# Transposing attention probabilities with small on-chip copies and VectorE in place of TensorE, in an fp32 attention and channel-mix kernel

## What was changed

In turns 0 to 14 TensorE no longer transposes the probabilities. The sync engine issues 16 copies from SBUF to SBUF per turn, which move each 32 x 32 square of `probs` (rows of 128 bytes) to where its transpose belongs. One VectorE transpose of 128 x 1,280 then turns every square in place, into `pT` in SBUF. `pT_hi` is copied from there by ScalarE in one instruction, and the low part is split: 768 columns on VectorE, 512 on GpSimd. The attention of b is run in turn b+1, between the transposes of x and the keys, with its `weigh`, its GpSimd addition and its store put off likewise. The last turn keeps the transposes on TensorE. Banks of PSUM are dealt out anew, and the waits that guarded the old ones go or move. ScalarE now copies x before it rectifies the keys and makes the mixes' high parts before those of t and v. VectorE has a new order as well.

```diff
+    SQ = 32
+    NB = P // SQ
+    LOWER_FROM = 768
...
-    KEY_BANK = (5, 6)
-    PROB_BANK = (7, 0, 1)
-    GATE_BANK = (2, 5)
-    T_BANK = (6, 3)
-    V_BANK = (4, 2)
-    FFN_BANK = (5, 7)
-    ATTN_BANK = (3, 6)
+    ATTN_BANK = (5, 6)
+    KEY_BANK = (7, 0)
+    GATE_BANK = (1, 2)
+    T_BANK = (3, 4)
+    V_BANK = (5, 6)
+    FFN_BANK = (1, 7)
     ATTN_ORDER = (3, 2, 1, 0)
-    LAST_ATTN_BANK = {3: 6, 2: 3, 1: 4, 0: 2}
+    PROB_BANK = (3, 4, 5)
+    LAST_ATTN_BANK = {3: 6, 2: 0, 1: 2, 0: 5}
...
-        neg_max, row_sum, inv_sum = sb("neg_max", [P, NT]), sb("row_sum", [P, NT]), sb("inv_sum", [P, NT])
+        neg_max, row_sum = sb("neg_max", [P, NT]), sb("row_sum", [P, NT])
+        inv_sum = [sb(f"inv_sum{n}", [P, NT]) for n in range(2)]
...
-        raw = {n: sb(f"raw_{n}", [P, NC, D]) for n in ("q", "k", "v", "kf", "r", "vf")}
+        raw_attn, raw_mix = sb("raw_attn", [P, 3, NC, D]), sb("raw_mix", [P, 3, NC, D])
+        raw = {n: raw_attn[:, i, :, :] for i, n in enumerate(("q", "k", "v"))}
+        raw.update({n: raw_mix[:, i, :, :] for i, n in enumerate(("kf", "r", "vf"))})
+        squares = raw_attn[:, :, :, :].rearrange("p n c o -> p (n c o)")[:, 0:PROB_COLS].rearrange("p (n a k) -> p n a k", a=NB, k=SQ)
+        pT = raw_mix[:, :, :, :].rearrange("p n c o -> p (n c o)")[:, 0:PROB_COLS]
...
+            def move_squares(b):
+                sp.wait_ge(exp_ready, 4 * b + 4)
+                if b > 0:
+                    sp.wait_ge(pT_made, b)
+                by_part = probs[:, :].rearrange("p (n g k) -> p n g k", g=NB, k=SQ)
+                for a in range(NB):
+                    for g in range(NB):
+                        sp.dma_start(squares[g * SQ:(g + 1) * SQ, :, a, :],
+                                     by_part[a * SQ:(a + 1) * SQ, :, g, :]).then_inc(squares_moved, 16)
+            def store(b):
+                sp.wait_ge(y_ready, 2 * b + 2)
+                sp.dma_start(out_v[b], x_all[:, b, :, :]).then_inc(y_stored, 16)
             for b in range(B - 1):
...
-                sp.wait_ge(y_ready, 2 * b + 2)
-                sp.dma_start(out_v[b], x_all[:, b, :, :]).then_inc(y_stored, 16)
+                move_squares(b)
+                if b > 0:
+                    store(b - 1)
+            store(B - 2)
...
             def transpose_x(b):
                 pe.wait_ge(xn_ready, 4 * b + 4)
-                if b > 0:
-                    pe.wait_ge(attn_added, 4 * b - 4)
-                    pe.wait_ge(v_lo_ready, 2 * b - 1)
...
             def project_t(b):
+                pe.wait_ge(xT_copied, 2 * b + 2)
...
-                if b == 0:
-                    pe.wait_ge(xT_copied, NC)
-                else:
-                    pe.wait_ge(relu_ready, 2 * b)
...
             def project_v(b):
+                if b == 0:
+                    pe.wait_ge(w_lo_ready, ATTN_W_AT["m"])
+                elif b > 1:
+                    pe.wait_ge(attn_added, 4 * b - 4)
                 for i in range(NT):
-                    if i == 2 and b > 0:
-                        pe.wait_ge(tanh_ready, 2 * b - 1)
...
-                    if i == 1:
-                        pe.wait_ge(v_lo_ready, 2 * b + 2)
+                    if b == 0 and i == 1:
+                        pe.wait_ge(w_lo_ready, ATTN_W_AT["v"])
+                        pe.wait_ge(w_whole_ready, MIX_W_AT["vf"])
+                    if b > 0 and i == 2:
+                        pe.wait_ge(ffn_gated, 2 * b - 1)
...
-                    pe.wait_ge(attn_added, 4 * b)
...
+                    if o == 1:
+                        pe.wait_ge(exp_ready, 4 * b + 1)
...
             def transpose_probs(b):
-                if b == 0:
-                    pe.wait_ge(w_whole_ready, MIX_W_AT["vf"])
                 pe.wait_ge(exp_ready, 4 * b + 4)
+                pe.wait_ge(attn_added, 4 * b)
...
+                pe.wait_ge(exp_ready, 4 * b + 4)
                 for i in range(NT):
-                    if i == 2:
-                        pe.wait_ge(relu_ready, 2 * b + 1)
...
+                pe.wait_ge(relu_ready, 2 * b + 2)
                 for i in range(NT):
-                    if i == 2:
-                        pe.wait_ge(pT_lo_ready, 3 * b + 1)
...
             def attention(b):
-                pe.wait_ge(pT_lo_ready, 3 * b + 3)
-                pe.wait_ge(t_lo_ready, min(2 * b + 4, 2 * B))
+                if b < B - 1:
+                    pe.wait_ge(pT_lo_ready, b + 1)
+                    pe.wait_ge(pT_rest_ready, b + 1)
+                else:
+                    pe.wait_ge(pT_lo_ready, b + 3)
+                pe.wait_ge(v_lo_ready, min(2 * b + 4, 2 * B))
...
+                if b > 0:
+                    attention(b - 1)
                 keys(b)
-                transpose_probs(b)
+                if not following:
+                    transpose_probs(b)
...
-                attention(b)
+            attention(B - 1)
         @block.scalar
         def _(sc):
...
             def exps(b):
+                if b > 0:
+                    sc.wait_ge(squares_moved, 16 * NB * NB * b)
...
             for b in range(B):
...
+                if following:
+                    for o in range(NC):
+                        copy_x(b + 1, o)
...
-                    if following:
-                        copy_x(b + 1, o)
-                for g, (lo, hi) in enumerate(PROB_GROUPS):
-                    sc.wait_ge(pT_ready, 3 * b + g + 1)
-                    nc.scalar.activation(pT_hi[:, lo:hi], psum[:, PROB_BANK[g], 0:hi - lo], ACT.Copy).then_inc(pT_hi_ready, 1)
...
+                if not following:
+                    for g, (lo, hi) in enumerate(PROB_GROUPS):
+                        sc.wait_ge(pT_ready, g + 1)
+                        nc.scalar.activation(pT_hi[:, lo:hi], psum[:, PROB_BANK[g], 0:hi - lo], ACT.Copy).then_inc(pT_hi_ready, 1)
...
-                    upper_t(b + 1)
-                    upper_v(b + 1)
...
-                if b + 2 < B:
-                    normalise(b + 2)
+                    upper_t(b + 1)
+                    if b + 2 < B:
+                        normalise(b + 2)
+                    upper_v(b + 1)
+                    sc.wait_ge(pT_made, b + 1)
+                    if b > 0:
+                        sc.wait_ge(attn_ready, 2 * b)
+                    nc.scalar.activation(pT_hi[:, :], pT[:, :], ACT.Copy).then_inc(pT_hi_ready, 1)
         @block.vector
         def _(dv):
...
+            def transpose_squares(b):
+                dv.wait_ge(squares_moved, 16 * NB * NB * (b + 1))
+                if b == 0:
+                    dv.wait_ge(mix_w_lo_ready, MIX_W_AT["vf"])
+                else:
+                    dv.wait_ge(pT_hi_ready, b)
+                    dv.wait_ge(pT_rest_ready, b)
+                nc.vector.transpose(pT[:, :], squares[:, :, :, :]).then_inc(pT_made, 1)
             def weigh(b):
+                dv.wait_ge(inv_ready, b + 1)
...
-                    nc.vector.scalar_tensor_tensor(out=x_all[:, b, i, :], in0=attn_tile(b, i), scalar=inv_sum[:, i:i + 1],
+                    nc.vector.scalar_tensor_tensor(out=x_all[:, b, i, :], in0=attn_tile(b, i), scalar=inv_sum[b % 2][:, i:i + 1],
                                                    in1=x_all[:, b, i, :], op0=ALU.mult, op1=ALU.add).then_inc(attn_added, 1)
             for b in range(B):
...
-                if b + 2 < B:
-                    statistics(b + 2)
                 dv.wait_ge(exp_ready, 4 * b + 4)
-                nc.vector.reciprocal(inv_sum[:, :], row_sum[:, :]).then_inc(inv_ready, 1)
+                nc.vector.reciprocal(inv_sum[b % 2][:, :], row_sum[:, :]).then_inc(inv_ready, 1)
...
+                if b > 0:
+                    weigh(b - 1)
+                if following:
                     difference(b + 1)
-                for g, (lo, hi) in enumerate(PROB_GROUPS):
-                    dv.wait_ge(pT_hi_ready, 3 * b + g + 1)
-                    nc.vector.tensor_tensor(pT_lo[:, lo:hi], psum[:, PROB_BANK[g], 0:hi - lo], f32(pT_hi[:, lo:hi]),
-                                            ALU.subtract).then_inc(pT_lo_ready, 1)
-                if following:
...
+                    if b + 2 < B:
+                        statistics(b + 2)
                     lower_t(b + 1)
+                    transpose_squares(b)
                     lower_v(b + 1)
+                    dv.wait_ge(pT_hi_ready, b + 1)
+                    nc.vector.tensor_tensor(pT_lo[:, 0:LOWER_FROM], pT[:, 0:LOWER_FROM], f32(pT_hi[:, 0:LOWER_FROM]),
+                                            ALU.subtract).then_inc(pT_lo_ready, 1)
+                else:
+                    for g, (lo, hi) in enumerate(PROB_GROUPS):
+                        dv.wait_ge(pT_hi_ready, B + g)
+                        nc.vector.tensor_tensor(pT_lo[:, lo:hi], psum[:, PROB_BANK[g], 0:hi - lo], f32(pT_hi[:, lo:hi]),
+                                                ALU.subtract).then_inc(pT_lo_ready, 1)
...
-                if not following:
-                    for h in range(2):
```

(38 more changed lines are left out.)

## The program it belongs to

```python
xn = layernorm(x)                                    # (16, 512, 256)
k, q, v = (einsum('bsi,oi->bso', xn, W) + b for W, b in ((Wk, bk), (Wq, bq), (Wv, bv)))
scores = where(causal, einsum('bqd,bkd->bqk', q, k) * 256 ** -0.5, -inf)
attention = einsum('bqk,bkd->bqd', softmax(scores), v)
x_prev = concatenate([zeros, xn[:, :-1]], axis=1)
r = sigmoid((mu_r * xn + (1 - mu_r) * x_prev) @ W_r.T)
k_act = square(relu((mu_k * xn + (1 - mu_k) * x_prev) @ W_k.T))
out = x + attention + r * (k_act @ W_v.T)
```

## Baseline

| quantity | value |
|---|---|
| median of 3 runs | 397.52 us (397.37 to 398.16) |
| time of the profiled execution | 397.87 us |
| its span in the trace | 396.0 us |
| TensorE matmul busy (PE) | 385.0 us, 97% |
| VectorE busy (DVE) | 303.4 us, 77% |
| ScalarE busy (ACT) | 255.6 us, 65% |
| GpSimd busy (POOL) | 238.9 us, 60% |
| chain that ended last | PE 93%, ACT 3%, DMA 2% |

### Its profile

The page is one execution under the profiler, slowest core; times in us unless marked ns, Lnnn a source line. Parts: engine busy times, 40 slices in busy tenths (PEclk is TensorE's granted clock), DMA queues, the critical chain, the costliest instruction groups (busy, mean ns, idle before and its releaser), DMA issues.

```text
span 396.0 us, 7244 instructions
## 1 busy us (share of the span) xinstructions
PE 385.0 (97%) x2692; PEld 358.9 (91%) x2692; DVE 303.4 (77%) x625; ACT 255.6 (65%) x577; POOL 238.9 (60%) x179
## 2 busy tenths in 40 slices
PE   5799999999999999999999999999999999999996
PEld 4678999999899999999999999999989999998986
DVE  2897879787787978778797877879787797976744
ACT  4489567485866748486574848757485874748360
POOL 6359555577655567755556775555776555674650
PEclk9699999999999999999999999999999999999999
DMA  7400030300303020030302103030110301010011
GB/s 227 145 2 1 2 106 2 92 17 2 107 2 106 2 74 34 1 108 2 106 2 60 48 1 108 2 106 2 52 55 1 108 2 53 2 41 14 1 55 53
DMA packets 18786, 18.81 MB, mean 47 GB/s; under 512 B 832, under 2 KB 18752, under 8 KB 18752
## 3 DMA queue, kind: packets, MB, share of 16 engines
q1 hardware_dynamic: 18048, 17.83, 14.5%
q10 hardware_dynamic: 544, 0.52, 0.4%
q0 software_dynamic: 160, 0.01, 0.2%
HBM read 9.97 MB, written 8.39 MB: 46 GB/s over the span
## 4 chain that ended last, share of the span: by engine, by line
PE 93%; ACT 3%; DMA 2%; POOLq 1%; DVE 0%; POOL 0%; issue 0%; DVEq 0%
PE psum L192 28%; PE psum L194 27%; PE psum L193 27%; PE psum L308 4%; PE psum L208 4%; DMA bias<-in_L_attn_bk 2%; PE psum L281 2%; PE psum L251 1%; POOLq L44 1%; ACT xn L395 0%; ACT pT_hi L463 0%; ACT mixr_hi L402 0%; ACT xT L379 0%; ACT v_hi L413 0%; POOL bias L629 0%
## 5 line engine op out<-in xcount | busy, mean ns | idle before, releaser
L445 ACT ACTIVATE probs<-psum,neg_max 128x512 f32<-128x512 f32 (+1 forms) x64 | 33.4, 528 | 80.7 <-DVE neg_max L578 80.7
L660 POOL TENSOR_TENSOR mixk_lo<-mixk,mixk_hi 128x1024 fp32r<-128x1024 f32 x16 | 38.6, 2415 | 63.5 <-ACT mixk_hi L402 63.5
L695 POOL TENSOR_TENSOR act_lo<-act,act_hi 128x512 fp32r<-128x512 f32 x32 | 49.8, 1576 | 6.6 <-ACT act_hi L466 6.6
L654 POOL TENSOR_TENSOR rstd<-var_eps,neg_half 128x4 f32<-128x4 f32 x16 | 16.3, 1019 | 58.8 <-DVE var_eps L497 58.8
L586 DVE SCALAR_TENSOR_TENSOR x_all<-psum,inv_sum,x_all 128x256 f32<-128x256 f32 x64 | 28.1, 480 | 28.5 <-PE psum L194 26.6
L194 PE MATMUL psum<-v_hi,pT_lo 128*128 128x256 f32 x160 | 45.3, 283 | 0.0
L192 PE MATMUL psum<-v_hi,pT_hi 128*128 128x256 f32 x160 | 45.3, 283 | 0.0
L193 PE MATMUL psum<-v_lo,pT_hi 128*128 128x256 f32 x160 | 45.3, 283 | 0.0
L691 POOL TENSOR_TENSOR act<-relu 128x512 f32<-128x512 f32 x32 | 39.4, 1250 | 8.4 <-ACT relu L452 8.4
L505 DVE SCALAR_TENSOR_TENSOR x_lo<-xT,x_hi 128x512 fp32r<-128x512 f32 x30 | 20.8, 693 | 28.5 <-ACT x_hi L382 28.5
L660 POOL TENSOR_TENSOR mixr_lo<-mixr,mixr_hi 128x1024 fp32r<-128x1024 f32 x16 | 38.5, 2405 | 0.0
(11 more groups left out here) (121 smaller groups left out, 1314.7 us busy)
## 6 DMA issues: line engine op xcount, KB each, us to landing
x_all<-in_L_attn_x SPq DMA_DIRECT2D x15, 512.0 KB, 4.7
out<-x_all SPq DMA_DIRECT2D x15, 512.0 KB, 3.2
x_all<-in_L_attn_x SPq DMA_DIRECT2D x2, 256.0 KB, 4.6
out<-x_all SPq DMA_DIRECT2D x4, 128.0 KB, 1.7
raw_q<-in_L_attn_Wq ACTq DMA_DIRECT2D x1, 256.0 KB, 4.5
raw_k<-in_L_attn_Wk ACTq DMA_DIRECT2D x1, 256.0 KB, 5.4
raw_kf<-in_L_ffn_W_k SPq DMA_DIRECT2D x1, 256.0 KB, 5.8
raw_v<-in_L_attn_Wv SPq DMA_DIRECT2D x1, 256.0 KB, 6.4
```

The source lines that it names most:

```text
L445: nc.scalar.activation(probs[:, PROB_AT[i]:PROB_AT[i] + (i + 1) * P], score_tile(i, (i + 1) * P), ACT.Exp, bias=neg_max[:, i:i + 1], accum ...
L654: nc.gpsimd.tensor_tensor(rstd[:, :], var_eps[:, :], neg_half[:, :], ALU.pow).then_inc(rstd_ready, 1)
L660: nc.gpsimd.tensor_tensor(lo[:, :, :], whole[:, :, :], f32(hi[:, :, :]), ALU.subtract).then_inc(lo_ready, 1)
L695: nc.gpsimd.tensor_tensor(act_lo[:, o, :], act[:, o, :], f32(act_hi[:, o, :]), ALU.subtract).then_inc(act_lo_ready, 1)
```

## Expected

TensorE bounded the loop before; after, VectorE's work and waits of 21.8 to 23.2 us lay either side of TensorE's 22.05 us. Turns of about 22.5 us, 15 x 0.8 = 12 us saved, gave 385.5 us (378 to 397).

## Timing with the edit

Change in run time: +17.3%.

| quantity | before | after |
|---|---|---|
| median | 397.51 us (397.37 to 398.16, 4 runs) | 466.49 us (465.9 to 468.08, 4 runs) |
| profiled execution / its span | 397.87 / 396.0 us | 466.34 / 464.6 us |
| one turn of the loop | 23.27 us | 27.8 to 28.6 us |
| mean granted TensorE clock | 0.991 | 0.930 |

The change made the kernel 17% slower: the ratio of the times is 1.173, with a 95% interval of 1.171 to 1.175.

A forecast was written before the change was run, and what follows sets the result against it.

The forecast's parts named there:

- TensorE gives up 1.25 us in 15 of 16 turns, 18.8 us in all: Transposes of the probabilities leave TensorE; a loop still bound by TensorE would save 18.8 us and end at 378.8 us.
- VectorE's own work, 19.3 to 20.2 us a turn: VectorE's 18.55 us, less 1.61 us of old `pT_lo`, plus 1.0 to 1.6 us of new and 1.3 to 1.6 us transpose.
- VectorE's waits, 2.5 to 3 us a turn: VectorE waits each turn for scores, exponentials and `x_hi`, on chains through TensorE and ScalarE; with its work 21.8 to 23.2 us.
- The copies are hidden: Copies of `probs` squares take well under half of 16 us, within about 13 us between exponentials and VectorE's transpose.
- The strongest way to a slower kernel: Copies cost 50 ns each, land some 5 us late and hold up VectorE's gating: turns of about 25 us, 423 us.

The follow-up runs named there:

- the new order: Changed kernel, all work kept: VectorE's diff and mixes before `weigh`, GpSimd's act before its addition, ScalarE's tanh behind `t_hi` and next `xn` after it; 414.3 us.

## Review

### Why the prediction was wrong

The forecast was 385.5 us (378 to 397) and faster with a chance of 0.83; the kernel took 466.5 us against 397.5 before. The main cause is the order that came with putting the attention off, not the new transposes. It makes one ring through VectorE and ScalarE set the turn (each waits for the other's results, from the last work of one turn into the first of the next; the two are 61% of the chain that ended last), and in that ring GpSimd's operations stand beside VectorE's mixes and slow them: 98.1 us in place of 57.5 for the same 64 instructions. With the same work in an order that parts most of the two in time, and with `v_hi` and `pT_hi` ahead of the next `xn`, the kernel took 414.3 us, so 52 of the 69 us lost are the order's. With GpSimd's addition, `act` and `act_lo` cut to 32 columns, the order kept, it took 394.8 us.

- **TensorE gives up 1.25 us in 15 of 16 turns, 18.8 us in all.** Right as a count of work, and without effect: TensorE was no longer the bound. With the transposes put back on it (and some waits of TensorE that this needs) the changed kernel took 460.8 us, 5.7 us less and not 18.8 us more.
- **VectorE's own work, 19.3 to 20.2 us a turn.** This was the step that failed. The trace has 22.1 us, in the turn from 199.75 to 228.32 us. The transpose (1.50 us, forecast 1.3 to 1.6) and `pT_lo` (1.23 us, forecast 1.0 to 1.6) were sized well. The mixes were not touched in the sum at all: they stood in VectorE's 18.55 us at the 3.56 us that they took before, when only one of the four stood beside GpSimd. Its own rows gave a sign of this: the same two operations took 2.16 us as `mixk` and 1.40 us as `mixr`, which it used as a range of speeds and not as a price that depends on the neighbour. After, they took 6.34 us. The forecast had read the order of VectorE, but not where GpSimd's work would land: it now waits up to 9.9 us for the put-off attention to be added, and then runs its addition, `act` and `act_lo` in one block of 9.8 us right beside diff and the mixes.
- **VectorE's waits, 2.5 to 3 us a turn.** The second step that failed: in the same turn the waits are 1.40 + 0.35 + 0.84 + 1.24 + 0.98 + 0.96 + 0.45 = 6.2 us. Two new ones are the change's. The next scores use the bank of the channel mix and so wait for VectorE's gating, which is the last thing that VectorE does; TensorE stood idle 53.3 us for it, came back at the lower clock, and VectorE waited for the scores in its turn (0.84 and 1.24 us). With the channel mix in other banks the kernel took 441.6 us. The other is `v_hi`, which stands on ScalarE behind the next `xn`, and that behind the statistics, which VectorE now makes after the mixes (1.40 us, and 0.35 us for `pT_hi`). 22.1 and 6.2 us, with 0.2 us of small gaps, make the 28.57 us of this turn.
- **The copies are hidden.** Right in the outcome: without the copies the changed kernel took 464.4 us, and in the full one VectorE never waited for them. The estimate of their time named the wrong term. It counted rows of 128 bytes, while the 16 issues alone take the sync engine 10.84 us a turn and the last copy 2 us more to land. That is nearly all of the 13 us that the forecast had for them; they stayed hidden with the help of a turn that had grown by 5 us. With GpSimd's work cut and turns of 22.69 us, VectorE did wait for copies, 3.4 us in all.
- **The strongest way to a slower kernel** was put down to late copies, with 423 us. Slower came true, but not for that reason.
- **What was not shown:** how the 25 us that other banks gave back and the 52 us of the other order split between contention, waits and clock. The parts overlap: both edits together gave 55 us. How much the contention costs alone is open. With GpSimd's work cut the whole loss was gone, but that run leaves work out, and with the transposes back on TensorE the mixes took 78.1 us in place of 98.1 and nearly all of the loss stayed, as VectorE waited longer for ScalarE. It also stays open what the last 17 us (14 us with other banks) over the kernel before are made of. The better order was not run with the transposes on TensorE, so what the new way of transposing costs or gives in that order is not known.

That VectorE and GpSimd disturb each other is also what the Trainium skill says, in "SBUF — State Buffer", section "Who interferes with whom": a VectorE instruction with two inputs in SBUF contends with a GpSimd instruction that reads SBUF, and one holds the shared ports for its whole duration while the other waits. The traces agree. A mix (two inputs in SBUF) takes 0.74 us with GpSimd idle and 1.5 to 1.6 us beside it, while the two `t_lo`, with one input in PSUM, take 1.27 us with GpSimd idle (the kernel before, from 205.69 us) and 1.27 us beside `act_lo` (the new order, from 212.72 us). A wait for a whole instruction is seen in the new order at `var_eps`, a VectorE operation of 128 x 4: it started at 211.53 us, just behind the first of GpSimd's two `act_lo`, and ended at 212.81 us, when that `act_lo` was done. It has only one input in SBUF, so two inputs are not the only case. The same section of the Trainium skill says that DMA never contends with a compute engine. The run without copies agrees: the mixes took 98.2 us without them and 98.1 us with them.

### What to carry to other kernels

When a change moves work on VectorE or GpSimd to another place in the turn, lay the two orders beside each other and price every VectorE instruction that reads two operands from SBUF twice, once alone and once beside GpSimd; here that one term was 2.8 us of a turn of 28. Follow the new turn as a ring: if the last thing of the slowest engine frees a bank that the first thing of the next turn needs, the other engines wait for it in every turn, and TensorE may also come back at a lower clock, as it did here; other banks gave 25 us back. A saving on the bounding engine is worth no more than the slack of the next ring: here VectorE had 4.75 us of idle time in a turn of 23.30 us before, and the change used up more than that. Many small copies are to be priced by their issues first.

### What the runs showed of the hardware

- A copy from SBUF to SBUF of 40 KB in rows of 128 bytes, issued by the sync engine, took about 0.66 us to issue (16 in 10.84 us) and about 2.1 us to land.
- Not only large operations suffer beside GpSimd. With the new order VectorE's write of `var_eps`, 128 x 4, took 1.28 us in place of 0.16 us, beside GpSimd's `act_lo` (the last line):

```profile
211.45 0.17 DVE L546 TENSOR_SCALAR neg_mean<-mv 128x4 f32<-128x4 f32 x1
211.53 1.28 DVE L547 TENSOR_SCALAR var_eps<-mv 128x4 f32<-128x4 f32 x1
...
211.48 2.55 POOL L777 TENSOR_TENSOR act_lo<-act,act_hi 128x512 fp32r<-128x512 f32 x2
```

- VectorE's 32 x 32 transpose of 128 x 1,280 fp32 took 1.50 us on average in every run that has it, also beside GpSimd's operations.
